# Wide transpose groups, two staging tiles for the rotation, and one residual add per unit

## What was changed

Three edits. The V transposes and those of `resid_ln` write eight side by side into a PSUM tile of 128x1024 bf16, and ScalarE copies 1,024 columns at once. In `resid_ln` the turned unit goes through a new SBUF tile `slT`, and the residual is added by one VectorE instruction over 4,096 columns. In the rotation of K, and in the same way of Q, `kbst` becomes two tiles taken in turn, with waits for the multiply that last used a tile, and one of two equal waits before the sum goes. The diff, with the hunk of Q left out:

```diff
-        kbst = sb1("kbst", [128, 512], BF16)
+        kbst = [sb1(f"kbst{j}", [128, 512], BF16) for j in range(2)]
...
                     if pas == 0:
+                        cs = ck[:, tt * 512:(tt + 1) * 512]
+                        sn = sk[:, tt * 512:(tt + 1) * 512]
+                        rot_done = {0: 0, 1: 0}
                         for kb in range(8):
+                            b2 = kb % 2
+                            p.w(vec, "ST", rot_done[b2])
                             p.w(vec, "ST")
                             p.w(vec, "SV")
-                            p.inc(vec.tensor_copy(kbst[:], pk[kb][:]), "SV")
-                            p.w(te, "SV")
-                            p.inc(te.matmul(pk[kb][:], rotb[:], kbst[:], start=True, stop=True), "ST")
-                            cs = ck[:, tt * 512:(tt + 1) * 512]
-                            sn = sk[:, tt * 512:(tt + 1) * 512]
+                            cpv = p.inc(vec.tensor_copy(kbst[b2][:], pk[kb][:]), "SV")
+                            p.w(te, "SV", cpv)
+                            rot_done[b2] = p.inc(te.matmul(pk[kb][:], rotb[:], kbst[b2][:],
+                                                           start=True, stop=True), "ST")
                             p.w(vec, "SV")
-                            p.inc(vec.tensor_mul(rst1[:], kbst[:], cs), "SV")
-                            p.w(vec, "ST")
+                            p.inc(vec.tensor_mul(rst1[:], kbst[b2][:], cs), "SV")
+                            p.w(vec, "ST", rot_done[b2])
                             p.w(vec, "SV")
                             p.inc(vec.tensor_mul(rst2[:], pk[kb][:], sn), "SV")
                             p.w(vec, "SV")
                             dst = Kfm[:, kb * S + tt * 512: kb * S + (tt + 1) * 512]
-                            p.w(vec, "SV")
                             p.inc(vec.tensor_add(dst, rst1[:], rst2[:]), "SV")
...
-                        trp = [sp.enter_context(nc.psum_tensor(f"trv{tt}{j}", [128, 128], BF16))
+                        trp = [sp.enter_context(nc.psum_tensor(f"trv{tt}{j}", [128, 1024], BF16))
                                for j in range(2)]
-                        for n in range(32):
-                            vb, tb = n // 4, n % 4
-                            j = n % 2
+                        for tb in range(4):
+                            j = tb % 2
                             gsem, gval = tr_guard[j]
                             p.w(te, gsem, gval)
                             p.w(te, "SV")
-                            ins = te.transpose(trp[j][:],
-                                               vstage[:, vb * 512 + tb * 128: vb * 512 + (tb + 1) * 128],
-                                               identb[:])
+                            for vb in range(8):
+                                ins = te.transpose(trp[j][:, vb * 128:(vb + 1) * 128],
+                                                   vstage[:, vb * 512 + tb * 128: vb * 512 + (tb + 1) * 128],
+                                                   identb[:])
                             tv = p.inc(ins, "ST")
                             p.w(sc, "ST", tv)
-                            dst = Vtm[:, (tt * 4 + tb) * 1024 + vb * 128: (tt * 4 + tb) * 1024 + (vb + 1) * 128]
+                            dst = Vtm[:, (tt * 4 + tb) * 1024: (tt * 4 + tb + 1) * 1024]
                             tr_guard[j] = ("SS", p.inc(sc.copy(dst, trp[j][:]), "SS"))
...
+            slT = sb4("slT", [128, D], BF16)
             with contextlib.ExitStack() as sp:
-                ptr = [sp.enter_context(nc.psum_tensor(f"p4{tag}{j}", [128, 128], BF16)) for j in range(2)]
+                ptr = [sp.enter_context(nc.psum_tensor(f"p4{tag}{j}", [128, 1024], BF16)) for j in range(2)]
...
-                    for ch in range(32):
-                        j = ch % 2
+                    for cg in range(4):
+                        j = cg % 2
                         p.w(te, "QC", qld)
                         gs, gv = tg[j]
                         p.w(te, gs, gv)
-                        ins = te.transpose(ptr[j][:], sl[:, ch * 128:(ch + 1) * 128], identb[:])
+                        for t in range(8):
+                            ch = cg * 8 + t
+                            ins = te.transpose(ptr[j][:, t * 128:(t + 1) * 128],
+                                               sl[:, ch * 128:(ch + 1) * 128], identb[:])
                         tv = p.inc(ins, "ST")
-                        p.w(vec, "ST", tv)
-                        p.w(vec, "QC", qld)
-                        tg[j] = ("SV", p.inc(vec.tensor_add(bufB[:, ch * 128:(ch + 1) * 128], ptr[j][:],
-                                                            bufA[:, ch * 128:(ch + 1) * 128]), "SV"))
+                        p.w(sc, "ST", tv)
+                        tg[j] = ("SS", p.inc(sc.copy(slT[:, cg * 1024:(cg + 1) * 1024], ptr[j][:]), "SS"))
+                    p.w(vec, "SS")
+                    p.w(vec, "QC", qld)
+                    p.w(vec, "SV")
+                    p.inc(vec.tensor_add(bufB[:], slT[:], bufA[:]), "SV")
...
-                        for ch in range(32):
-                            j = ch % 2
+                        for cg in range(4):
+                            j = cg % 2
                             p.w(te, "SV")
                             gs, gv = tg[j]
                             p.w(te, gs, gv)
-                            ins = te.transpose(ptr[j][:], x1b[:, ch * 128:(ch + 1) * 128], identb[:])
+                            for t in range(8):
+                                ch = cg * 8 + t
+                                ins = te.transpose(ptr[j][:, t * 128:(t + 1) * 128],
+                                                   x1b[:, ch * 128:(ch + 1) * 128], identb[:])
                             tv = p.inc(ins, "ST")
                             p.w(sc, "ST", tv)
-                            tg[j] = ("SS", p.inc(sc.copy(sl[:, ch * 128:(ch + 1) * 128], ptr[j][:]), "SS"))
+                            tg[j] = ("SS", p.inc(sc.copy(sl[:, cg * 1024:(cg + 1) * 1024], ptr[j][:]), "SS"))
```

More of the change, by code:

```diff
@@ L215, in build @@
         wqt = [sb1(f"wqt{j}", [128, 512], BF16) for j in range(4)]
-        qbst = sb1("qbst", [128, OWN], BF16)
+        qbst = [sb1(f"qbst{j}", [128, OWN], BF16) for j in range(2)]
         rst1 = sb1("rst1b", [128, 512], F32)
@@ L238, in build @@
                     guard[b] = p.inc(ins, "ST")
+                rot_done = {0: 0, 1: 0}
                 for ob in range(4):
                     h = g * 4 + ob
+                    b2 = ob % 2
+                    p.w(vec, "ST", rot_done[b2])
                     p.w(vec, "ST")
                     p.w(vec, "SV")
-                    p.inc(vec.tensor_copy(qbst[:, 0:512], pq[ob * 2][:]), "SV")
+                    p.inc(vec.tensor_copy(qbst[b2][:, 0:512], pq[ob * 2][:]), "SV")
                     p.w(vec, "SV")
-                    p.inc(vec.tensor_copy(qbst[:, 512:1024], pq[ob * 2 + 1][:]), "SV")
-                    p.w(te, "SV")
-                    te.matmul(pq[ob * 2][:], rotb[:], qbst[:, 0:512], start=True, stop=True)
+                    cpv = p.inc(vec.tensor_copy(qbst[b2][:, 512:1024], pq[ob * 2 + 1][:]), "SV")
+                    p.w(te, "SV", cpv)
+                    te.matmul(pq[ob * 2][:], rotb[:], qbst[b2][:, 0:512], start=True, stop=True)
                     p.w(te, "ST")
-                    p.inc(te.matmul(pq[ob * 2 + 1][:], rotb[:], qbst[:, 512:1024], start=True, stop=True), "ST")
+                    rot_done[b2] = p.inc(te.matmul(pq[ob * 2 + 1][:], rotb[:], qbst[b2][:, 512:1024],
+                                                   start=True, stop=True), "ST")
                     for hf in range(2):
@@ L253, in build @@
                         p.w(vec, "SV")
-                        p.inc(vec.tensor_mul(rst1[:], qbst[:, hf * 512:(hf + 1) * 512], cs), "SV")
-                        p.w(vec, "ST")
+                        p.inc(vec.tensor_mul(rst1[:], qbst[b2][:, hf * 512:(hf + 1) * 512], cs), "SV")
+                        p.w(vec, "ST", rot_done[b2])
                         p.w(vec, "SV")
```

## The computation

```python
# hidden 4096, 32 query heads, 8 key/value heads of 128; x is (4, 2048, 4096) float32
q, k, v = x @ wq.T, x @ wk.T, x @ wv.T
q = q * cos + rotate_half(q) * sin
k = k * cos + rotate_half(k) * sin
scores = q @ k.T / sqrt(128)                      # causal
allowed = causal & (top 8 chunks of 16 keys | first 128 keys | last 128 keys)
x1 = layernorm(x + softmax(where(allowed, scores, NEG)) @ v @ wo.T)
gates = softmax over the 16 best of x1 @ Wr.T     # 64 experts of rank 16
y = layernorm(x1 + 2 * sum over experts of gate * (x1 @ A.T) @ B.T)
```

## Baseline

| | us |
|---|---|
| measured time, median of 2 runs | 6408.43 (6406.01 to 6410.85) |
| the profiled execution's own time | 6393.59 |
| its span, slowest core (core 2) | 6392.0 |
| spans of the 8 cores | 6330.5 to 6392.0 |
| busy: PE / DVE / ACT | 3224.6 / 2092.4 / 1051.3 |
| V transposes (L196), first to last | 565.3 to 897.7 |
| first norm, transposes (L543, L577), first to last | 5012.6 to 5497.5 |
| second norm, transposes (L543), first to last | 6010.3 to 6367.6 |

### Its profile

One profiled execution on the slowest core, in us unless ns is written; L12 is line 12 of the kernel. 1 busy time (PEld: TensorE's weight loads), 2 busy tenths in 40 slices (PEclk: granted clock), 3 DMA queues, 4 the chain that ended last, 5 costly groups with the idle time before them and its releaser, 6 DMA issues.

```text
span 6392.0 us, 59378 instructions; the slowest of 8 cores (6330.5 to 6392.0 us)
## 1 busy us (share of the span) xinstructions
PE 3224.6 (50%) x14003; PEld 1406.0 (22%) x14240; DVE 2092.4 (33%) x5093; ACT 1051.3 (16%) x2588; POOL 762.0 (12%) x1444
## 2 busy tenths in 40 slices
PE   5657665656612333444455555557777322375311
PEld 1222222222201111222222232333223111132100
DVE  1120002121255555555454554440000223211233
ACT  0000100000012233333333443440000112100000
POOL 2323232333200000000000000001212000121000
PEclk8988888888855555555555555558888655587655
DMA  8878787877700000000000000007777332373333
GB/s 125 127 102 126 112 128 116 122 115 115 113 1 7 7 1 7 1 7 1 7 1 7 1 1 7 1 1 159 164 163 166 112 105 92 102 161 68 88 99 112
DMA packets 408706, 471.27 MB, mean 74 GB/s; under 512 B 168064, under 2 KB 284800, under 8 KB 404032
## 3 DMA queue, kind: packets, MB, share of 16 engines
q0 software_dynamic: 207360, 252.27, 27.3%
q1 hardware_dynamic: 201024, 215.19, 10.9%
HBM read 652.41 MB, written 67.11 MB: 113 GB/s over the span
## 4 chain that ended last, share of the span: by engine, by line
DVE 27%; PE 21%; DMA 21%; issue 14%; ACT 10%; DVEq 2%; another core or an unknown queue 2%; SPq 2%; POOL 1%; ACTq 0%; POOLq 0%; PEldq 0%
DMA wqt<-wqT 5%; PE pw L491 5%; ACT Ebuf L434 5%; DVE Cm L381 4%; PE pq L235 3%; PE pk L160 3%; DMA wkvt<-wkT 3%; ACT Ebuf L441 3%; PE psS L423 3%; DMA wot<-woT 3%; DVE SBc L372 2%; DVE Cm L383 2%; DVE Pn L452 2%; DMA wkvt<-wvT 2%; PE pB L758 2%
## 5 line engine op out<-in xcount | busy, mean ns | idle before, releaser
L160 PE MATMUL pk<-xbt,wkvt 128*128 128x512 bf16 x2006 | 515.2, 405 | 201.2 <-DMA wkvt<-wkT 84.9
L235 PE MATMUL pq<-xot,wqt 128*128 128x512 bf16 x2008 | 497.5, 393 | 178.9 <-DMA wqt<-wqT 143.9
L491 PE MATMUL pw<-oft,wot 128*128 128x512 bf16 x2007 | 472.1, 390 | 180.6 <-DMA oft<-oscr 141.9
L312 PE MATMUL ptr<-identb,Pn 128*128 128x128 bf16 x2304 | 286.1, 306 | 516.5 <-DVE Pn L452 516.5
L482 POOL DMA_DIRECT2D wot<-woT x256 | 135.6, 530 | 3111.9 <-ACTq L97 2608.7
L327 PE MATMUL pso<-PT,Vtm 128*128 128x128 bf16 x2304 | 337.5, 265 | 252.8 <-ACT PT L318 98.2
L361 PE MATMUL psS<-Kfm,Qfm 128*128 128x512 bf16 (+1 forms) x624 | 319.4, 549 | 285.2 <-ACT Ebuf L434 279.2
L318 ACT COPY PT<-ptr 128x1024 bf16<-128x1024 bf16 (+3 forms) x384 | 294.3, 801 | 654.6 <-PE ptr L312 654.6
L312 PEld LDWEIGHTS ptr<-identb,Pn 128*128 128x128 bf16 x2304 | 225.4, 138 | 632.7 <-issue 632.7
L434 ACT ACTIVATE Ebuf<-psS,ngm 128x512 bf16<-128x512 f32 (+2 forms) x512 | 300.7, 587 | 310.3 <-PE psS L423 248.2
L327 PEld LDWEIGHTS pso<-PT,Vtm 128*128 128x128 bf16 x2304 | 239.6, 104 | 370.1 <-issue 319.0
(11 more groups left out here) (113 smaller groups left out, 3561.3 us busy)
## 6 DMA issues: line engine op xcount, KB each, us to landing
xot<-xoT POOLq DMA_DIRECT2D x256, 256.0 KB, 5.4
oft<-oscr SPq DMA_DIRECT2D x256, 256.0 KB, 4.3
xbt<-xbT POOLq DMA_DIRECT2D x256, 128.0 KB, 5.5
wkvt<-wkT POOLq DMA_DIRECT2D x128, 256.0 KB, 7.1
wkvt<-wvT POOLq DMA_DIRECT2D x128, 256.0 KB, 6.9
wqt<-wqT POOLq DMA_DIRECT2D x256, 128.0 KB, 6.3
wot<-woT POOLq DMA_DIRECT2D x256, 128.0 KB, 4.5
x1t<-x1Tscr SPq DMA_DIRECT2D x96, 256.0 KB, 3.8
```

The lines of the kernel that those rows point to most:

```text
L160: ins = te.matmul(pk[kb][:], wkvt[b][:, kb * 128:(kb + 1) * 128], xbt[b][:], start=(ch == 0), stop=(ch == 31))
L235: ins = te.matmul(pq[ob * 2 + hf][:], wqt[b][:, ob * 128:(ob + 1) * 128], xot[b][:, hf * 512:(hf + 1) * 512], start=(ch == 0), stop=(ch == ...
L312: ins = te.transpose(ptr[j][:, t * 128:(t + 1) * 128], Pn[:, kt * 128:(kt + 1) * 128], identb[:])
L491: ins = te.matmul(pw[blk * 2 + hf][:], wot[b][:, blk * 128:(blk + 1) * 128], oft[b][:, hf * 512:(hf + 1) * 512], start=(ch == 0), stop=(ch ...
```

## Forecast, written ahead of the run

Where the change acts, short handshakes on one chain, not an engine, were taken as the bound. Savings of 34 (V), 55 (transposes back), 66 (transpose and add) and 5 us (rotations) gave 6250 us, range 6205 to 6305.

## On the chip

Faster: a run takes 2.7% less time than it did.

The changed kernel takes 6228.58 us (median of 9 runs, 6203.84 to 6246.82) where the kernel before took 6401.77 us beside it (8 runs, 6384.03 to 6419.56). The ratio is 0.9728 with a 95% interval of 0.9708 to 0.9749, so 174 us less (161 to 187). The profiled execution took 6203.84 us.

What follows compares the result with a forecast made beforehand.

Steps and rivals of the forecast that it cites:

- transpose and add: Layer norm units: 14.1 us each becomes 5.4 for wide groups plus 4.6 for one add; 16 units save 66 us.
- the transposes back: First norm's transposes after normalising: 12.3 us becomes 5.4 us with wide groups, 8 times, saving 55 us.
- the path is bound by handshakes and lies on the chain: V pass and norms: short handshakes, not an engine, set the time; units load, compute and store strictly in turn.
- The price of four wide groups: Four groups of eight transposes over two banks, priced from attention's rows: about 5.4 us with copies, bank wait and handshakes.
- the 5 that the prediction names for both stages: The granted clock, said to be the same 5 tenths in both stages on the profile page.
- the wide add: Norms: one add instruction over 4096 columns, priced like the sum over that width at 4.42 us, plus 0.2 us handshake.
- V 34 us forecast: V pass: 13.9 us of narrow transposes and waits becomes 5.4 us in each of 4 token blocks.
- the V pass might give nothing because transfers set its end: V pass: 34 us lost; with a half-pace add, 55 us gain remains, 6353 us. Within 2%: chance 0.21.
- The rotation, counted as 5 us: Rotations: VectorE still does four operations in order; the dropped wait is at most part of 0.17 us; 5 us counted.
- The sum forecast: Whole kernel: 155 us from V pass and norms, plus 5 us from the rotations, 160 us less.

## Review

### Why the prediction was right

The main cause: the kernel before moved every 128 columns through one of two small PSUM tiles, and TensorE had to wait for each to be copied out before it could refill it. Wide groups pay that round trip once for eight transposes. By the rows that is 166 of the 174 us: 72 for transpose and add in 16 units of the norms, 59 for the transposes back in 8, and 35 for V. It was tested by putting the narrow transposes of the norms' first half back into the changed kernel, all else kept: a unit's transposes and add went from 10.05 to 17.29 us, and the kernel from 0.973 to 0.993 of the time before. With eight small tiles in place of two, still narrow, the same work took 12.99 us, and the kernel 0.979. So of the 7.24 us a unit that width saves there, 4.30 are the wait for a tile, and 2.94 are left when transposes go one at a time without that wait. There TensorE set the pace, with 7.86 us for 32 single transposes, 0.25 us apiece, against 0.12 in groups of eight, and the copies followed 0.37 us behind. What in a single transpose, with a wait and a signal of its own, costs the difference, no run shows.

The Trainium skill, "Perfetto Trace Analysis", section "Identifying Performance Opportunities", under "Optimization Strategy", says that the same gap repeating on an engine can mean that SBUF or PSUM has no room for the next tile, and points to the number of buffers and the tile sizes. The kernel with eight tiles agrees: the gap of 0.27 us that came back with every pair of narrow transposes was all but gone. A ScalarE copy of 128 columns took 266 ns and one of 1,024 columns 1013 ns. The Trainium skill's "VectorE: DVE Perf Modes", section "The TRN2 errata — SBUF-src ops pay a fixed extra latency per instruction", gives a ScalarE copy from PSUM to SBUF 172 cycles and, with no speed-up, one more a column at 1.2 GHz, from which I estimate 250 and 997 ns. The trace's 266 and 1013 ns agree within 16 ns.

Point by point:

- That the path is bound by handshakes and lies on the chain: right. Units run strictly in turn, and with the norms' edits alone the two norms became 130 us shorter and the kernel 0.982 of the time before (0.978 to 0.9864).
- The price of four wide groups, taken from attention as 5.4 us: right. The transposes back took 5.42 us, and V's 5.86 us up to the next block's first multiply. The page's slices show V at 8 tenths of the clock, not the 5 that the prediction names for both stages, but they average over the multiplies; in V's transposes alone the granted clock was 0.50 before and after, the lower level of 1.2 GHz, as in attention's. Transpose and add, forecast as 10.0 us, took 10.05, and the wide add itself 4.42 us, as the sum over the same width did.
- The savings: V 34 us forecast and 35 measured, transposes back 55 and 59, transpose and add 66 and 72. All three came out low for one reason: the old time was counted as sixteen pairs, 12.3 and 14.1 us, and was 12.79 and 14.58, since the way in and out of the loop and an occasional longer turn were left out.
- That the V pass might give nothing because transfers set its end: it did not happen. With the V edit alone the gap between the last casts and the next block's multiplies fell to 5.86 us and ended on ScalarE's copy; the kernel took 0.9957 of the time before (0.9923 to 0.9992).
- The rotation, counted as 5 us: VectorE's four operations for one head and 512 tokens of K went from 3.26 to 3.19 us, 2 us in all, and with the rotation's edit alone the kernel took 0.9986 (0.9963 to 1.001), not to be told from nothing. A second staging tile could not help where VectorE does the four operations in order and waits almost nowhere.

The sum forecast was 160 us; the rows give 166 for the wide groups and 2 for K's rotation, and 174 (161 to 187) was measured, so the 168 lie inside the interval and leave no rest to explain. The K stage was 10 us shorter in the changed kernel's profile, but that is not the change's doing: with the rotation's edit alone it took 444.4 us, where the kernel before took 443.4, and its length differs by 22 us between the cores of one run. On the other side, six of the eight cores took some 12 us longer in the second norm than the other two, it seems by a collision of transfers between paired cores that the prediction did not see. Two cores did so in the kernel before, and the slowest core is one of them in both profiles, so this takes little from the difference between the two.

### What to carry to other kernels

Where a row shows two engines in turn with gaps of a quarter of a microsecond between short instructions, price the loop by the round trip for a tile, not by busy time: fill a wide tile with eight transposes before handing it over, which saves both the waits and the price of going one at a time. More tiles alone bring back a good half (4.30 of 7.24 us here), and a wide add fed by narrow copies of another engine lost 2.7 us a unit. If the kernel already does the same thing wide elsewhere, that stage's rows are the best price for the new one.

### What the runs showed of the hardware that was not expected

Two cores of a pair seem to slow each other when their norms run about 8 us apart. In the second norm a unit's store of `y` takes 6.3 us on most cores but up to 7.6 on some. The chain of waits of the changed kernel on core 4 (start, us, what):

```profile
5873.05 6.28 DMA y<-bufBb
...
5882.70 11.26 DMA bufAb<-x1scr
```

The same view on core 5, its partner, 7.8 us behind. Each core's times count from its own first instruction, so this and every distance between cores below takes the two to have started together, which no row shows:

```profile
5880.88 7.20 DMA y<-bufBb
...
5892.79 8.83 DMA bufAb<-x1scr
```

And on core 0, whose partner stores 20 us later:

```profile
5850.10 6.28 DMA y<-bufBb
...
5859.62 9.57 DMA bufAb<-x1scr
```

By these times core 5's store runs into core 4's load; its store takes 7.20 in place of 6.3 us, and core 4's load 11.26 us where core 0's took 9.57. The period of a unit is 44.4 to 44.7 us in the three pairs that stand 7.0 to 8.1 us apart, and 43.0 and 42.9 in the pair that stands 19 apart. In the seven profiled kernels, 28 pairs, the 12 whose nearest stores began 6.3 to 8.9 us apart all had one core's store at 6.9 us or more in the fourth unit, and the 16 that stood 11.6 us or more apart all had 6.26 to 6.32. The kernel before had one such pair, with 49.0 and 49.2 us a unit where the others took 47.1 to 47.2; the changed kernel had three, the norms' edits alone one. In the kernel with eight small tiles one pair drifted apart, 8.0, 9.2, 9.8 and then 11.9 us, and the store took 7.26, 7.62, 7.42 and then 6.26 us. Seven times the 1.6 us a unit make up the difference between a second norm of 317.1 us in the changed kernel and of 305.6 with the norms' edits alone. The offsets differ from run to run; no run set them on purpose, so that the offset is the cause is read from these pairs and not tested.

The Trainium skill, "HBM Reference", in its section "Specifications (TRN2)", says that the two cores of a pair share the bandwidth of their memory. The pairs agree with that; which part of the path is shared here no run shows.

And ScalarE's short copies overlap: three copies of 128 columns that had fallen behind their transposes took 0.60 us together, though each is 0.27 us long in the records, so they began about 0.17 us apart. Behind single transposes over eight tiles that speed was not used: 32 copies took 7.87 us, 0.246 us apiece, because the transposes came no faster.
